# Two-layer MoE kernel: a shared weight piece loaded ahead of the zero prefill, group widths in steps of 8, small third blocks over four column tiles

## The chip, the cores and the metric

One core of one Trainium2 chip runs the whole program. The metric is the device time of one execution in microseconds (us), lower is better. The kernel before takes 1109.2 us (median of three runs, 1108.84 to 1109.54).

## The reference

The input is x of shape (4, 512, 16, 16): 1024 tokens of 512 channels. Two layers follow each other; each is a channel mixer ("conv") and a mixture of experts ("ffn"), both added to x. The change touches the first ffn and the loads that lie around the first conv.

```python
e1 = relu(w1 @ xf + b1); e2 = relu(w2 @ xf + b2)          # first conv: attention over 256 positions
assembly = relu(w3 @ xf + b3)
attn = softmax(einsum('ndi,ndj->nij', e1, e2))
y = alpha * einsum('ncj,nij->nci', xf, attn) + assembly
...
probs = softmax(x @ router_weight)                        # first ffn: 16 experts, 4 for each token
top_vals, top_idx = top_k(probs, 4)
gate, up = split(einsum('th,ehi->eti', x, gate_up_proj))  # 512 -> 2 * 1024
expert_out = einsum('eti,eih->eth', silu(gate) * up, down_proj)
routed = einsum('te,eth->th', aff, expert_out)
shared = (silu(x @ shared_gate_w) * (x @ shared_up_w)) @ shared_down_w
...
x * sigmoid(...)                                          # second conv, then a second, quantised ffn: 8 experts
```

## The kernel before, in words

Each engine has one program written out by hand; semaphores alone order them. SP issues almost all loads from one queue, in program order.

**The first part.** The first conv runs in eight steps of 128 tokens. In step i, TensorE (PE) forms the scores of step i + 1 (`scores`), transposes the attention of step i (`attention_T`), forms the assembly (`assemble`, L1756) and multiplies attention by values (`attend`, L1782). VectorE (DVE) takes the row maximum (`row_max`, L1052), adds the assembly and mixes (`mix`, L1061). ScalarE (ACT) runs `soft` (exp, L737) and `attT_out` (a copy, L744), which `attend` waits for. Between these steps ACT and DVE also turn the six 1 MB pieces of the shared expert's weights from float32 into two float16 halves: ACT writes the high half (`shared_hi`, L718), DVE the low half (`shared_lo`, L1040, which counts `s_cv0`). There are five staging buffers (`stage`, NSTG = 5), so the sixth piece, number 5, goes into the first one after piece 0 has been converted (`s_cv0 >= 1`). In ACT's order `shared_hi(5)` stands in step 3, behind `attT_out(3)` and ahead of `soft(5)` and `attT_out(4)`. SP's order is: pieces 0 to 4, six small parameter loads, a prefill of the whole DRAM table `xs_rows` from one row of SBUF, the wait on `s_cv0`, piece 5. The end of the prefill (`s_zx`) is waited for by ACT ahead of the row copies of the second shared window and by POOL ahead of the scatter of rows.

**The expert windows.** PE then works through 20 windows: four of 256 tokens with the shared expert's weights, then the 16 routed experts, sorted by their number of rows on the chip. The window at rank r has a fixed width `SIZES[r]`; its rows stand in `xs_rows` from `BASES[r]` on. An expert with more rows than its width would send the rest to a loop of extra 128-row tiles behind the windows. Here "rank r" is the r-th routed window, from 0. In a window PE does
- the gate and up products (`gate_up`, L1860): 192 matmuls whose moving operand has as many columns as the window is wide. They are in four quarters. Widths up to 256 take two 128-row chunks of the hidden dimension in a unit (`per_piece` 1), wider ones take one (`per_piece` 2).
- behind the second, third and fourth quarter, the transposes of the next window's row blocks (`rows_T`, L1850): blocks of up to 128 rows, three for widths over 256, else two. They wait for the load of those rows (`xs`).
- the down products: 24 matmuls of 512 columns for each full block (`down_k`, L1870). The last block, where it has at most 64 rows, takes `down_pair` (L1880): two of the eight chunks at a time, in the upper and the lower 64 output partitions. ACT then copies the lower half to `rtb` (L832), and DVE adds both (L1299) and scales (L1300). Full blocks are scaled by DVE alone (L1303).

During a window ACT and DVE prepare the next expert's weights. Behind each quarter stand `silu` (ACT L776), `h_value` (DVE L1250), `h_high` (ACT L783, L786) and `h_low` (DVE L1259, L1263) of its units, and then the conversion of one piece: `convert` (ACT L805) and `split_lo` (DVE L1270, which counts `s_lo`). Pieces 4 and 5 follow behind the fourth quarter. SP loads each piece five pieces ahead, once `s_lo` says that its buffer is free. The rows of the window after the next stand in SP's order between the pieces 4 and 5 of that window, so they are issued when the last piece of the next window has been split.

POOL adds each finished block to the DRAM table `acc_rows` by an indirect DMA, one at a time.

Of the kernel before, what the change touches and what calls it, by code (L numbers as in the profile page):

```python
# [5 lines left out]
ALU = mybir.AluOpType  # L6
# [7 lines left out]
P = 128  # L14
# [4 lines left out]
def metaformer_kernel(nc, x, cw1, cb1, cw2, cb2, cw3, cb3, alpha, lnw, rw, gup, dwn, shg, shu, shd,  # L19
                      cfc, bnw, bnb, Wg, Wd, Ng, Nd, sWg, sWd, sNg, sNd, gnw, Wgate, Wsg, out):  # L20
    NB, C, IH, IW = x.shape
# [9 lines left out]
    KD = I0 // P  # L31
# [17 lines left out]

    SWIN = 256  # L50
    NSW = T // SWIN
    SIZES = (320, 304, 304, 304, 288, 272, 272, 272, 256, 256, 256, 256, 240, 240, 240, 224)
    assert len(SIZES) == E0 and max(SIZES) <= 320
    BASES = [sum(SIZES[:r]) for r in range(E0)]
    OVB = -(-sum(SIZES) // P) * P
# [5 lines left out]
    blocks = [[(b, min(P, n - b)) for b in range(0, n, P)] for n in wide]  # L61
# [10 lines left out]
    with ExitStack() as ctx:  # L72
# [7 lines left out]
        bank = [ps[:, i, :] for i in range(8)]  # L80
# [17 lines left out]
        rtb = sb("rtb", [P, C], F32)  # L98
# [77 lines left out]
        xbf_t = xbs[:, :, :].rearrange("p t n -> p (t n)").bitcast(F32)  # L176
# [12 lines left out]
        def hT(n):  # L189
            return hT_f.bitcast(F16)[:, 0:2 * KD * n].rearrange("p (k h n) -> p k h n", h=2, n=n)  # L190
# [214 lines left out]
        def slots_used(w, b):  # L405

            return sum(len(blocks[v]) > b for v in range(NSW, w + 1))

        def halves_before(w):

            return sum(blocks[v][-1][1] <= P // 2 for v in range(NSW, w))

        def slot_before(w, b):

# [25 lines left out]
        def _(sp):  # L440
# [32 lines left out]
            for c in range(NSTG):  # L473
                load_shared(c)
            sp.dma_start(cfc_s[:, :, :], cfc.rearrange("(c p) k -> p c k", p=P)).then_inc(s_par1, 16)
            sp.dma_start(bn_s[:, 0, :], bnw.rearrange("(c p) -> p c", p=P), allow_slow_non_contiguous=True).then_inc(s_par1, 16)
            sp.dma_start(bn_s[:, 1, :], bnb.rearrange("(c p) -> p c", p=P), allow_slow_non_contiguous=True).then_inc(s_par1, 16)
            sp.dma_start(gnw_s[:, :], gnw.rearrange("(c p) -> p c", p=P), allow_slow_non_contiguous=True).then_inc(s_par1, 16)
            sp.dma_start(wcat[:, :, 0:E1], Wgate.rearrange("(c p) e -> p c e", p=P)).then_inc(s_par1, 16)
            sp.dma_start(wcat[:, :, E1:E1 + 1], Wsg.rearrange("(c p) e -> p c e", p=P), allow_slow_non_contiguous=True).then_inc(s_par1, 16)  # L480
            sp.wait_ge(s_zr, 1)
            sp.dma_start(xs_dram.rearrange("(t p) n -> p t n", p=P),
                         zrow.bitcast(I32).unsqueeze(1).to_broadcast([P, XROWS // P, XW // 2])).then_inc(s_zx, 16)
            sp.wait_ge(s_cv0, 1)
            load_shared(5)

            sp.wait_ge(s_ord, 1)
            for w in range(NSW, NWIN):
# [209 lines left out]
        def _(act):  # L698
# [109 lines left out]
            def window(w, first):  # L808

                for q in range(4):  # L810
                    first(2 * q)
                    for u in range(q * per_piece[w], (q + 1) * per_piece[w]):
                        silu(w, u)
                        if u == q * per_piece[w]:
                            first(2 * q + 1)
                        h_high(w, u)
                    if w + 1 < NWIN and w + 1 != NSW and 1 <= q < len(blocks[w + 1]) + 1:
                        rows_in(w + 1, q - 1)
                    if NSW <= w + 1 < NWIN:
                        convert(w + 1, q)  # L820
                if w + 1 == NSW:
                    for b in range(len(blocks[NSW])):
                        rows_in(NSW, b)
                if NSW <= w + 1 < NWIN:
                    convert(w + 1, 4)
                    convert(w + 1, 5)
                if w >= NSW and blocks[w][-1][1] <= P // 2:
                    b, m = len(blocks[w]) - 1, blocks[w][-1][1]
                    act.wait_ge(s_down, block0[w + 1])
                    if halves_before(w):  # L830
                        act.wait_ge(s_osb, block0[w] - block0[NSW])
                    act.copy(rtb[0:m, :], bank[4 + b][P // 2:P // 2 + m, :]).then_inc(s_half, 1)  # L832

            def never(at):
                pass
# [154 lines left out]
        def _(dve):  # L990
            step = [0]

            def link(ins):
                step[0] += 1
                ins.then_inc(s_dstep, 1)
                dve.wait_ge(s_dstep, step[0])
# [288 lines left out]
            def keep(w, b):  # L1285
# [9 lines left out]
                    dve.wait_ge(s_ost, 16 * slot_before(w, b))  # L1295
                dve.wait_ge(s_slot, block0[w] + b + 1 - block0[NSW])
                if m <= P // 2:
                    dve.wait_ge(s_half, halves_before(w) + 1)
                    link(dve.tensor_tensor(rtb[0:m, :], rtb[0:m, :], bank[4 + b][0:m, :], ALU.add))  # L1299
                    dve.tensor_scalar(osb[0:m, b, :], rtb[0:m, :], pw[0:m, w % 3, b:b + 1], 1.0 / WSCALE,  # L1300
                                      ALU.mult, ALU.mult).then_inc(s_osb, 1)
                    return
# [407 lines left out]
        def _(pe):  # L1710
# [160 lines left out]
                                     start=(kk == 0 and hh == 0 and wh == 0), stop=(kk == KD - 1 and hh == 1))  # L1871
                return last

            def down_pair(to, par, k2, b0, m, n):

                for hh, wh in ((0, 0), (0, 1), (1, 0)):
                    for j in range(2):
                        kk = k2 + j
                        n0 = 4 * CH + kk * C
                        last = pe.matmul(to[j * (P // 2):j * (P // 2) + m, :], hT(n)[:, kk, hh, b0:b0 + m],  # L1880
                                         wbuf[:, par, wh, n0:n0 + C], start=(k2 == 0 and hh == 0 and wh == 0),
                                         stop=(k2 == KD - 2 and hh == 1))
                return last

            def converted(w, c):
# [6 lines left out]
            def window(w, between):  # L1892
# [22 lines left out]
                    pe.wait_ge(s_osb, block0[w] - block0[NSW])  # L1915
                for b, (b0, m) in enumerate(blocks[w]):
                    if w >= NSW and m <= P // 2:
                        for k2 in range(0, KD, 2):
                            last = down_pair(bank[4 + b], par, k2, b0, m, n)
                        last.then_inc(s_down, 1)  # L1920
                        continue
                    for kk in range(KD):
# [203 lines left out]
```

## Time and profile before

| | |
|---|---|
| median of 3 runs | 1109.2 us |
| the profiled execution | 1109.65 us, of which its span is 1107.9 us |
| PE busy | 896.8 us (81% of the span) |
| DVE busy | 670.8 us (61%) |
| ACT busy | 514.4 us (46%) |
| POOL busy | 201.1 us (18%) |
| chain that ended last | PE 57%, DVE 16%, DMA 8%, issue 6%, ACT 6%, POOL 3%, unknown queue 3% |
| mean granted clock of PE | 0.873 |

The busy shares are means over stages. The first 145 us are the first conv, then come the shared windows, the routed windows (280.7 to 845 us), and the second layer. The chain that ended last is the series of instructions and waits, followed back from the end, in which each step was released by the one before it.

### The profile page before, as it was taken

The numbers are of one execution on the slowest core, as the hardware profiler recorded it, in microseconds if no ns is written. First come the engines' busy times: TensorE is split into PE (matmuls) and PEld (weight loads), VectorE is DVE, ScalarE is ACT, GpSimd is POOL, SyncE is SP. The second block draws the span as 40 slices with busy tenths as digits, with TensorE's granted clock in tenths as the row PEclk, the third lists the DMA queues.
The fourth block names the chain that finished last, engine by engine and source line by source line (L and its number), as shares of the span: only waits on it lengthen the run. The fifth ranks groups of instructions, "written<-read, shape, count | busy, mean of one in ns | idle before, by whom it ended". The sixth has DMA issues, their size and how long they took to land.

```text
span 1107.9 us, 16231 instructions
## 1 busy us (share of the span) xinstructions
PE 896.8 (81%) x6131; PEld 614.4 (55%) x6135; DVE 670.8 (61%) x1286; ACT 514.4 (46%) x657; POOL 201.1 (18%) x199
## 2 busy tenths in 40 slices
PE   6863899999899999999999999999995223724653
PEld 4321477777556666766677677788783112701211
DVE  5352646835556566566656666556651886777973
ACT  4511241124546445455544555645442797425651
POOL 2000001066001110111111100011111000447554
PEclk8986889999999999999999999999998555656665
DMA  9994000544864765677567776677745354024128
GB/s 336 317 368 149 0 1 1 190 177 169 285 215 135 224 199 180 180 225 221 163 201 229 225 242 207 209 242 244 225 135 150 115 184 168 1 76 152 39 76 190
DMA packets 136786, 195.18 MB, mean 176 GB/s; under 512 B 10017, under 2 KB 85921, under 8 KB 136450
## 3 DMA queue, kind: packets, MB, share of 16 engines
q1 hardware_dynamic: 124544, 163.48, 44.6%
q0 software_dynamic: 11184, 30.33, 10.5%
q8 instruction: 51, 0.84, 0.3%
q10 hardware_dynamic: 978, 0.30, 0.1%
q14 instruction: 29, 0.24, 0.1%
HBM read 145.88 MB, written 48.20 MB: 175 GB/s over the span
## 4 chain that ended last, share of the span: by engine, by line
PE 57%; DVE 16%; DMA 8%; issue 6%; ACT 6%; POOL 3%; another core or an unknown queue 3%; SPq 1%; DVEq 0%; ACTq 0%; POOLq 0%
PE ps L1860 32%; PE ps L1870 15%; DMA xbs<-xs_rows 3%; DVE wbuf L1270 2%; ACT wbuf L805 2%; DMA area<-n_L_ffn_shared_up_w_dram 2%; PE ps L1880 2%; PE ps L1850 2%; PE ps L1782 2%; POOL xg_rows L670 1%; PE ps L1756 1%; DMA area<-og_rows,back 1%; DMA acc_rows<-xbs,slot 1%; POOL area L694 1%
## 5 line engine op out<-in xcount | busy, mean ns | idle before, releaser
L1860 PE MATMUL ps<-area,wbuf 128*128 128x256 f16 (+6 forms) x3840 | 449.3, 278 | 1.1 <-ACT area L795 1.1
L1860 PEld LDWEIGHTS ps<-area,wbuf 128*128 128x128 f16 x3840 | 375.0, 98 | 67.9 <-issue 3.4
L1270 DVE SCALAR_TENSOR_TENSOR wbuf<-area,wbuf 128x2048 f16<-128x2048 f32 x96 | 217.2, 2290 | 109.7 <-ACT wbuf L805 109.7
L1870 PE MATMUL ps<-wbuf,area 128*128 128x512 f16 (+2 forms) x960 | 211.2, 379 | 0.1
L805 ACT ACTIVATE wbuf<-area 128x2048 f16<-128x2048 f32 x96 | 179.9, 1905 | 0.0
L615 POOL DMA_INDIRECT acc_rows<-xbs,slot x40 | 65.5, 1638 | 513.2 <-DVE xbs L1303 348.2
L1870 PEld LDWEIGHTS ps<-wbuf,area 128*128 128x128 f16 (+2 forms) x960 | 96.0, 101 | 106.0 <-DVE area L1259 0.6
L1250 DVE SCALAR_TENSOR_TENSOR hbuf<-ps,sil 128x512 f32<-128x512 f32 (+6 forms) x112 | 61.5, 549 | 80.0 <-PE ps L1860 79.8
L776 ACT ACTIVATE sil<-ps 128x512 f32<-128x512 f32 (+6 forms) x112 | 53.8, 481 | 93.6 <-PE ps L1860 93.4
L783 ACT CAST area<-hbuf 128x512 f16<-128x512 f32 (+2 forms) x48 | 29.1, 607 | 124.5 <-DVE hbuf L1250 124.5
L786 ACT CAST area<-hbuf 128x304 f16<-128x304 f32 (+3 forms) x64 | 27.8, 435 | 99.6 <-DVE hbuf L1250 99.6
L1259 DVE TENSOR_TENSOR area<-hbuf,area 128x512 f16<-128x512 f32 (+2 forms) x48 | 34.4, 716 | 33.0 <-ACT area L783 33.0
L1263 DVE TENSOR_TENSOR area<-hbuf,area 128x304 f16<-128x304 f32 (+3 forms) x64 | 29.7, 463 | 32.1 <-ACT area L786 32.1
L795 ACT COPY area<-ps 128x1024 f16<-128x1024 f16 (+6 forms) x48 | 42.9, 894 | 9.0 <-PE ps L1850 8.9
L606 POOL DMA_INDIRECT xs_rows<-xbs,dest x32 | 36.4, 1137 | 58.1 <-DVE dest L1240 48.7
L1782 PE MATMUL ps<-wbuf 128*128 128x512 f32 x32 | 20.1, 760 | 30.7 <-ACT wbuf L744 30.7
L2050 PE MATMUL ps<-identb,area 128*128 128x128 bf16 x64 | 8.2, 270 | 36.3 <-DVE area L1639 36.3
L598 POOL TENSOR_TENSOR wbuf<-wbuf,tri 128x2048 f32<-128x2048 f32 x1 | 4.5, 4517 | 163.8 <-DVE wbuf L1146 163.8
L1850 PE MATMUL ps<-ident,xbs 128*128 128x128 f16 (+6 forms) x384 | 27.6, 214 | 7.5 <-DMA xbs<-xs_rows 6.3
L2061 PE MATMUL ps<-wbuf,area 128*128 128x512 bf16 x61 | 26.3, 574 | 7.1 <-ACT area L935 6.9
L2050 PEld LDWEIGHTS ps<-identb,area 128*128 128x128 bf16 x64 | 4.7, 116 | 48.9 <-DVE area L1639 48.9
L2002 PE MATMUL ps<-wbuf,ones 128*128 128x60 f32 x16 | 5.5, 445 | 30.7 <-DVE wbuf L1465 30.7
(346 smaller groups left out, 985.5 us busy)
## 6 DMA issues: line engine op xcount, KB each, us to landing
area<-_L_ffn_gate_up_proj_dram SPq DMA_DIRECT2D x128, 512.0 KB, 4.5
area<-in_L_ffn_down_proj_dram SPq DMA_DIRECT2D x32, 1024.0 KB, 7.2
xs_rows<-area SPq DMA_DIRECT2D x1, 17457.0 KB, 52.5
area<-in_L_ffn_Wg_dram SPq DMA_DIRECT2D x8, 1024.0 KB, 5.6
xbs<-xs_rows SPq DMA_DIRECT2D x28, 264.5 KB, 9.0
area<-in_L_ffn_Wd_dram SPq DMA_DIRECT2D x8, 512.0 KB, 6.6
acc_rows<-rtb POOLq DMA_DIRECT2D x1, 2304.0 KB, 15.3
wbuf<-in_x_dram SPq DMA_DIRECT2D x4, 512.0 KB, 5.9
```

Of the source, the lines that this page charges most:

```text
L606: pool.indirect_dma_start(xs_dram, bass.IndirectOffsetOnAxis(dest[:, k, i:i + 1], 0), xbs[:, i, :].bitcast(I32), None).then_inc(s_scat, 16)
L615: pool.indirect_dma_start(acc_dram, bass.IndirectOffsetOnAxis(slot[0:m, w % 3, b:b + 1], 0), osb[0:m, b, :], None, compute_op=ALU.add).the ...
L776: act.activation(sil[:, g % 2, 0:n], bank[2 * (g % 2)][:, 0:n], ACT.Silu, scale=1.0 / WSCALE)\
L795: act.copy(xT(w % 2, wide[w])[:, :, b0:b0 + m], src[:, :, 0:m]).then_inc(s_xTs, 1)
L805: act.activation(wbuf[:, (w - NSW + 1) % 2, 0, c * CH:(c + 1) * CH], stage[:, n % NSTG, :], ACT.Copy, scale=WSCALE).then_inc(s_hi, 1)
L1250: dve.scalar_tensor_tensor(out=hbuf[:, g % 2, 0:n], in0=bank[2 * (g % 2) + 1][:, 0:n], scalar=1.0 / WSCALE, in1=sil[:, g % 2, 0:n], op0=AL ...
L1259: dve.tensor_tensor(at[:, :, 1, :], hbuf[:, g % 2, 0:2 * n].rearrange("p (k n) -> p k n", k=2), at[:, :, 0, :], ALU.subtract).then_inc(s_h ...
L1270: dve.scalar_tensor_tensor(out=wbuf[:, at, 1, c * CH:(c + 1) * CH], in0=stage[:, n % NSTG, :], scalar=WSCALE, in1=wbuf[:, at, 0, c * CH:(c ...
L1782: last = pe.matmul(bank[6][:, :], attT[:, i % 2, j, :], xnT[:, n * TPI + j, :], start=(j == 0), stop=(j == TPI - 1))
L1850: last = pe.transpose(to[:, j * (P // 2):j * (P // 2) + m // 2].bitcast(F16), src, ident16[0:m, 0:m])
L1860: last = pe.matmul(to[:, j * n:(j + 1) * n], wbuf[:, par, wh, n0:n0 + P], xT(at, n)[:, xh * CC + k, :], start=first, stop=(k == CC - 1 and ...
L1870: last = pe.matmul(to[0:m, :], hT(n)[:, kk, hh, b0:b0 + m], wbuf[:, par, wh, n0:n0 + C], start=(kk == 0 and hh == 0 and wh == 0), stop=(kk ...
```

## The change

Three edits stand in it. Piece 5 of the shared expert is issued ahead of three of the small loads and of the prefill. The 16 widths, all multiples of 16 before, become multiples of 8; their sum goes from 4304 to 4184, and the prefilled table from 66 to 65 tiles of 128 rows. And a last block of at most 32 rows takes four chunks at a time, in four groups of 32 output partitions; ACT then copies three of the four partial sums, and DVE makes three additions instead of one.

```diff
-    SIZES = (320, 304, 304, 304, 288, 272, 272, 272, 256, 256, 256, 256, 240, 240, 240, 224)
+    SIZES = (312, 304, 304, 296, 280, 272, 272, 264, 248, 240, 240, 240, 240, 232, 224, 216)
...
+        def parts_of(m):
+            return 4 if m <= P // 4 else 2 if m <= P // 2 else 1
...
+        partial = [rtb[:, :], xbf_t[:, 3136:3136 + C], xbf_t[:, 3136 + C:3136 + 2 * C]]
...
+            sp.wait_ge(s_cv0, 1)
+            load_shared(5)
             sp.dma_start(gnw_s[:, :], gnw.rearrange("(c p) -> p c", p=P), allow_slow_non_contiguous=True).then_inc(s_par1, 16)
...
             sp.dma_start(xs_dram.rearrange("(t p) n -> p t n", p=P),
                          zrow.bitcast(I32).unsqueeze(1).to_broadcast([P, XROWS // P, XW // 2])).then_inc(s_zx, 16)
-            sp.wait_ge(s_cv0, 1)
-            load_shared(5)
...
-                    act.copy(rtb[0:m, :], bank[4 + b][P // 2:P // 2 + m, :]).then_inc(s_half, 1)
+                    for j in range(1, parts_of(m)):
+                        p0 = j * (P // parts_of(m))
+                        act.copy(partial[j - 1][0:m, :], bank[4 + b][p0:p0 + m, :]).then_inc(s_half, 1)
...
-                    dve.wait_ge(s_half, halves_before(w) + 1)
-                    link(dve.tensor_tensor(rtb[0:m, :], rtb[0:m, :], bank[4 + b][0:m, :], ALU.add))
+                    for j in range(1, parts_of(m)):
+                        dve.wait_ge(s_half, halves_before(w) + j)
+                        link(dve.tensor_tensor(rtb[0:m, :], partial[j - 1][0:m, :],
+                                               bank[4 + b][0:m, :] if j == 1 else rtb[0:m, :], ALU.add))
...
-                    for j in range(2):
+                    for j in range(parts):
                         kk = k2 + j
...
-                        for k2 in range(0, KD, 2):
-                            last = down_pair(bank[4 + b], par, k2, b0, m, n)
+                        for k2 in range(0, KD, parts_of(m)):
+                            last = down_parts(bank[4 + b], par, k2, parts_of(m), b0, m, n)
```

SP's queue between piece 4 of the shared expert and the first routed piece, before: `shared_down` are the pieces 4 and 5, `xs_rows<-area` is the prefill.

```order
L455 DMA area<-in_L_ffn_shared_down_w_dram 128x4x512
L475 DMA cfc_s<-in_L_conv_cfc_w_dram 128x4x3
L476 DMA bn_s<-in_L_conv_bn_w_dram 128x4x1
L477 DMA bn_s<-in_L_conv_bn_b_dram 128x4x1
L478 DMA gnw_s<-in_L_ffn_gate_norm_w_dram 128x4x1
L479 DMA wcat<-in_L_ffn_W_gate_dram 128x4x8
L480 DMA wcat<-in_L_ffn_W_shared_gate_dram 128x4x1
L482 DMA xs_rows<-area 128x66x529
L455 DMA area<-in_L_ffn_shared_down_w_dram 128x4x512
```

The same place of SP's queue in the changed program (its lines stand 6 further down).

```order
L461 DMA area<-in_L_ffn_shared_down_w_dram 128x4x512
L481 DMA cfc_s<-in_L_conv_cfc_w_dram 128x4x3
L482 DMA bn_s<-in_L_conv_bn_w_dram 128x4x1
L483 DMA bn_s<-in_L_conv_bn_b_dram 128x4x1
L461 DMA area<-in_L_ffn_shared_down_w_dram 128x4x512
L486 DMA gnw_s<-in_L_ffn_gate_norm_w_dram 128x4x1
L487 DMA wcat<-in_L_ffn_W_gate_dram 128x4x8
L488 DMA wcat<-in_L_ffn_W_shared_gate_dram 128x4x1
L490 DMA xs_rows<-area 128x65x529
```

Piece 5 moved past three small loads and the prefill, which is one tile of 128 rows shorter.

DVE around the end of the window at rank 6 (width 272 in both), before: two full blocks (L1303), the last block (L1299, L1300), then the first unit of the window at rank 7.

```order
L1270 SCALAR_TENSOR_TENSOR wbuf<-area,wbuf 128x2048 x3
L1303 TENSOR_SCALAR xbs<-ps,pw 128x512 x2
L1299 TENSOR_TENSOR rtb<-rtb,ps 16x512
L1300 TENSOR_SCALAR xbs<-rtb,pw 16x512
L1250 SCALAR_TENSOR_TENSOR hbuf<-ps,sil 128x272
L1263 TENSOR_TENSOR area<-hbuf,area 128x272
```

The same place of DVE's program in the changed kernel.

```order
L1278 SCALAR_TENSOR_TENSOR wbuf<-area,wbuf 128x2048 x3
L1313 TENSOR_SCALAR xbs<-ps,pw 128x512 x2
L1308 TENSOR_TENSOR rtb<-rtb,ps 16x512
L1308 TENSOR_TENSOR rtb<-xbs,rtb 16x512 x2
L1310 TENSOR_SCALAR xbs<-rtb,pw 16x512
L1258 SCALAR_TENSOR_TENSOR hbuf<-ps,sil 128x264
L1271 TENSOR_TENSOR area<-hbuf,area 128x264
```

Two more additions stand ahead of the next window's first unit, and that unit is 8 columns narrower.

## Rows read from the trace of the kernel before

**Rows 1.** Busy time by stretch: PE, PEld, DVE, ACT, POOL; clock, DMA, GB/s.

```profile
63.00:97.00 34.00, 11.19 (x27) 4.12 (x25) 10.71 (x26) 1.27 (x4) 0.00 (x0) 0.68 0.98 339
```

**Rows 2.** Chain that ended last, first conv: start us, us, what.

```profile
66.63 29.90 another core or an unknown queue
```

**Rows 3.** ACT's timeline, first conv: start us, us, line, operation [idle before, releaser].

```profile
66.27 0.36 ACT L744 COPY wbuf<-ps 128x256 f32<-128x256 f32 x1
96.55 1.91 ACT L718 ACTIVATE wbuf<-area 128x2048 f16<-128x2048 f32 x1 [29.92 <-DMA area<-L_ffn_shared_down_w_dram]
98.37 0.46 ACT L737 ACTIVATE wbuf<-ps,nmx 128x256 f32<-128x256 f32 x1
```

**Rows 4.** PE's timeline, first conv and first shared window.

```profile
59.33 1.98 PE L1782 MATMUL ps<-wbuf 128*128 128x512 f32 x4
...
73.07 1.12 PE L1757 MATMUL ps<-area,ones 1*128 1x512 f32 x2
99.23 3.61 PE L1782 MATMUL ps<-wbuf 128*128 128x512 f32 x4 [25.04 <-ACT wbuf L744]
...
161.16 0.61 PE L1850 MATMUL ps<-ident,xbs 128*128 128x128 f16 x8
```

**Rows 5.** DVE's timeline, first conv.

```profile
30.80 2.29 DVE L1040 SCALAR_TENSOR_TENSOR wbuf<-area,wbuf 128x2048 f16<-128x2048 f32 x1 [9.74 <-ACT wbuf L718]
...
75.13 0.42 DVE L1052 TENSOR_REDUCE nmx<-ps 128x1 f32<-128x256 f32 x1
...
102.94 0.75 DVE L1061 SCALAR_TENSOR_TENSOR res<-ps,sm,res 128x512 f32<-128x512 f32 x1 [26.53 <-PE ps L1782]
```

**Rows 6.** SP's timeline, the queue around the prefill (time of the issue).

```profile
35.88 1.90 SPq L477 DMA_DIRECT2D bn_s<-in_L_conv_bn_b_dram  x1
...
41.58 0.51 SPq L482 DMA_DIRECT2D xs_rows<-area  x1
```

**Rows 7.** DMA issues, the prefill: count, KB each, median us to landing.

```profile
xs_rows<-area SPq DMA_DIRECT2D x1, 17457.0 KB, 52.5
```

**Rows 8.** PE's timeline, window at rank 6 (width 272), start of rank 7.

```profile
518.66 11.29 PE L1860 MATMUL ps<-area,wbuf 128*128 128x272 f16 x96
...
541.90 0.35 PE L1850 MATMUL ps<-ident,xbs 16*128 16x16 f16 x8
542.19 10.53 PE L1870 MATMUL ps<-wbuf,area 128*128 128x512 f16 x48
552.65 2.76 PE L1880 MATMUL ps<-wbuf,area 128*16 128x512 f16 x24
555.35 11.29 PE L1860 MATMUL ps<-area,wbuf 128*128 128x272 f16 x96
```

**Rows 9.** PE's timeline, ranks 11 (width 256) and 12 (240), start of 13.

```profile
689.40 10.64 PE L1860 MATMUL ps<-area,wbuf 128*128 128x256 f16 x96
...
721.69 10.00 PE L1860 MATMUL ps<-area,wbuf 128*128 128x240 f16 x96
732.63 0.62 PE L1850 MATMUL ps<-ident,xbs 128*128 128x128 f16 x8 [0.93 <-DMA xbs<-xs_rows]
...
753.68 10.00 PE L1860 MATMUL ps<-area,wbuf 128*128 128x240 f16 x96
```

**Rows 10.** Waits from 586 to 842 us: us in total, times, longest.

```profile
PE ps L1850 <- DMA xbs<-xs_rows: 3.2, 4, 0.9
```

**Rows 11.** DVE's timeline: last block of rank 6, last pieces in ranks 7, 11, 12.

```profile
556.16 0.68 DVE L1299 TENSOR_TENSOR rtb<-rtb,ps 16x512 f32<-16x512 f32 x1 [0.34 <-ACT rtb L832]
...
584.33 6.70 DVE L1270 SCALAR_TENSOR_TENSOR wbuf<-area,wbuf 128x2048 f16<-128x2048 f32 x3 [1.37 <-ACT wbuf L805]
...
715.90 6.69 DVE L1270 SCALAR_TENSOR_TENSOR wbuf<-area,wbuf 128x2048 f16<-128x2048 f32 x3 [1.12 <-ACT wbuf L805]
...
747.65 6.70 DVE L1270 SCALAR_TENSOR_TENSOR wbuf<-area,wbuf 128x2048 f16<-128x2048 f32 x3 [1.15 <-ACT wbuf L805]
```

**Rows 12.** ACT's timeline, copy of the last block of rank 6.

```profile
555.46 0.58 ACT L832 COPY rtb<-ps 16x512 f32<-16x512 f32 x1 [4.08 <-PE ps L1880]
```

More of the change, by code:

```diff
@@ L407, in slots_used @@
             return sum(len(blocks[v]) > b for v in range(NSW, w + 1))
+        def parts_of(m):
+            return 4 if m <= P // 4 else 2 if m <= P // 2 else 1
         def halves_before(w):
-            return sum(blocks[v][-1][1] <= P // 2 for v in range(NSW, w))
+            return sum(parts_of(blocks[v][-1][1]) - 1 for v in range(NSW, w))
+        partial = [rtb[:, :], xbf_t[:, 3136:3136 + C], xbf_t[:, 3136 + C:3136 + 2 * C]]
         def slot_before(w, b):
@@ L1872, in down_k, with down_parts @@
                 return last
-            def down_pair(to, par, k2, b0, m, n):
+            def down_parts(to, par, k2, parts, b0, m, n):
                 for hh, wh in ((0, 0), (0, 1), (1, 0)):
-                    for j in range(2):
+                    for j in range(parts):
                         kk = k2 + j
                         n0 = 4 * CH + kk * C
-                        last = pe.matmul(to[j * (P // 2):j * (P // 2) + m, :], hT(n)[:, kk, hh, b0:b0 + m],
+                        p0 = j * (P // parts)
+                        last = pe.matmul(to[p0:p0 + m, :], hT(n)[:, kk, hh, b0:b0 + m],
                                          wbuf[:, par, wh, n0:n0 + C], start=(k2 == 0 and hh == 0 and wh == 0),
-                                         stop=(k2 == KD - 2 and hh == 1))
+                                         stop=(k2 == KD - parts and hh == 1))
                 return last
```

## The prediction

> **What bounds the kernel now.** I read the chain that ended last first, because the busy shares of the page mix stages with different limits. PE holds most of that chain, so the question is where PE waits and where it is full.
>
> In the first conv it waits. From 63 to 97 us PE is busy for 11.19 us of 34, at a mean granted clock of 0.68 of full speed [rows 1], and one link of 29.90 us stands in the chain there [rows 2]. The chain can't name it; ACT's timeline can. ACT ends the copy of step 3 at 66.63 and starts the high half of the last shared piece at 96.55, after 29.92 us of idle time that ends with the landing of `shared_down` [rows 3]. That is piece 5. Behind it in ACT's order stand the exponential and the copy that `attend` of step 4 needs, so PE, which finished its assembly at 73.07 + 1.12 = 74.19, starts `attend` at 99.23, 25.04 us later [rows 4]. Piece 5 lands late because it is issued behind the prefill, which goes out at 41.58 [rows 6] and takes 52.5 us to land [rows 7], to 94.1.
>
> In the wide routed windows PE is full. At rank 6 its groups follow each other without idle time, from 518.66 to 555.35, 36.69 us [rows 8]. In the windows of at most 256 rows it almost is: small waits for the next window's rows stand ahead of the first transposes, 3.2 us in total [rows 10], one of them 0.93 us in rank 12 [rows 9].
>
> **The change, part by part.** The sum is made against the profiled execution, 1109.65 us; the median of the runs shown is 0.45 us below it.
>
> *Piece 5 ahead of the prefill.* SP now waits for `s_cv0` behind the `bn_b` load, whose issue ends at 35.88 + 1.90 = 37.78 [rows 6]. DVE's first low half ended at 30.80 + 2.29 = 33.09 [rows 5], so the new wait is over before SP comes to it. Queued behind it are three small loads, which only the second layer uses, and the prefill. At the prefill's rate 1 MB takes 1024 x 52.5 / 17457 = 3.1 us [rows 7]; even with 15 us more for issue and queue it lands by 56, and ACT comes to it at 66.63 [rows 3]. Now the next late thing sets PE's start. ACT converts piece 5 until 68.5, and then the exponential of step 5 waits for its row maximum, which DVE ends at 75.13 + 0.42 = 75.55 [rows 5]; DVE's work ahead of that waits for nothing that moves. From the start of that exponential to PE's start of `attend` went 99.23 - 98.37 = 0.86 us [rows 3, 4], so PE starts at about 76.45. Its four matmuls took 3.61 us after the long idle time and 1.98 us in step 2 without one [rows 4]; a wait of 2.3 us is left, so I bound them by these two. DVE goes on at 102.94 now [rows 5], 0.1 us behind PE's end; it will at 78.5 to 80.2. What follows is a chain over PE, DVE and ACT with all data present, and moves as a whole. **Gain 22.8 to 24.4, taken 23.6 us.** It costs the prefill at most the 3.1 us of piece 5, less 0.8 us for the tile it lost: it ends near 97. Its first user is the row copy behind the transposes that stand at 161.16 now [rows 4] and would at 137.6. That cover is 40 us; with it gone each us would count.
>
> *Narrower windows.* The first 96 matmuls take 11.29 us at 272 columns, 10.64 at 256 and 10.00 at 240 [rows 8, 9]: 0.0405 and 0.040 us for a column, so 0.08 us for the 192 of a window. Before, even and odd multiples of 16 columns cost the same; no row shows a multiple of 8, and I take the same slope. The widths lose 120 columns: **9.6 us**, of which 80 columns, 6.4 us, lie in ranks 8 to 14. Down products don't shorten, since their moving operand has 512 columns whatever the block.
>
> *Four column tiles.* Blocks of 24, 16, 16 and 8 rows occur at ranks 4 to 7. The 24 matmuls of the last block take 555.35 - 552.65 = 2.70 us with two tiles; a full block's matmul takes (552.65 - 542.19) / 48 = 218 ns [rows 8], so 24 of them one by one would take 5.23 us: two tiles run 1.94 times as fast. Four would at best take 5.23 / 4 + 0.09 = 1.40 us, the 0.09 being the pair's own loss, and at worst the 2.70 of now. Issue is no limit before that: eight transposes with 16 columns take 0.29 us (541.90 to 542.19), 36 ns for each with its weight load, and the four-tile rate needs 55. I take 1.45, near the lower end, as the two tiles came within 0.09 of theirs: 1.25 us each, **5.0 us** (bounds 0 and 5.2).
>
> The Trainium skill (TensorE: Matmul & The Clock Gate, Measured speedup vs the span model) has 2.38 times for three column tiles; the same efficiency would make an estimate of 3.2 times for four, 1.65 us, 4.2 us in all and a sum 0.8 us later. Its section The mechanism says that weight loads overlap running matmuls only where the row groups differ, which column tiles' don't, and so speaks against a gain. The pair's 112 ns per matmul [rows 8] already disagree with a strict reading; four tiles are in no row.
>
> What it adds: two ACT copies of 0.58 us [rows 12], at a place where ACT had idled 4.08 us before the first one; and two DVE additions of some 0.7 us each [rows 11]. POOL's adding of the block starts 1.4 us later, with nothing of PE behind it.
>
> *What the shorter windows uncover.* The rows for the window after the next are issued when DVE has split the next expert's last piece. Call C the time from a window's start to the end of that split, P the window's length on PE, G the time to the first transposes. Rank 11: C = 715.90 + 6.69 - 689.40 = 33.19 and P = 32.29 [rows 9, 11]. Then in rank 12 PE was ready for the transposes at 731.70 (G = 10.01) and they ran at 732.63 [rows 9]: 10.04 us behind the split's end at 722.59. So a window waits W = C + 10.04 - P - G, with C and P of the window before it. C falls by 0.53 from 256 to 240 columns (rank 12: 747.65 + 6.70 - 721.69 = 32.66), P without its wait by 1.23 (31.99 - 0.93 = 31.06) and G by 0.64: narrowing raises W, and a wait in one window lengthens P and lowers the next one's. At rank 7, C is 584.33 + 6.70 - 555.35 = 35.68 [rows 8, 11], about 35.4 at 264, and P becomes 36.69 - 0.29 (no third transposes) - 0.64 - 1.25 = 34.5. From there the formula gives, for ranks 8 to 14, W = 0.6, 0.7, 0.95, 0.7, 0.95, 1.0 and 1.6: 6.5 us where there were 3.2, **3.3 us given back**. Ahead of rank 8 the formula gives nothing. But DVE starts the next window late behind the four-tile blocks: its splits end 0.2 us after PE's window, then come two full blocks, then three additions and a scaling, some 0.7 us each, so that the next first unit, wanted 2.8 us into the window (24 of the 96 matmuls), starts past 4. PE doesn't need it until the up products of the third unit, at 7, but the conversions shift by 0.4 to 0.8 us and with them the rows in ranks 7 and 8: **1.2 us more**. Bounds of this term: nothing, if rows land faster as DMA has less to carry, and 6.4 us, if ranks 8 to 14 keep their length.
>
> **Sum**: 23.6 + 9.6 + 5.0 - 3.3 - 1.2 = 33.7 us. 1109.65 - 33.7 = 1075.95, on the median's footing **1075.5 us**.
>
> **The rivals.**
> - *Four tiles are no faster than two* (weight loads of tiles with one row group in series): 1075.5 + 5.0 = 1080.5. For it: no row has four. Against: 36 ns for a weight load with its transpose.
> - *ACT and DVE become the bound*: the chain of six conversions, which at width 240 takes C = 32.66 against PE's own 31.06, eats all of the 80 columns in ranks 8 to 14 and delays ranks 5 to 7 too: 6.4 - 3.3 plus about 2 more, 1080.6. Against: rank 12's splits end at 754.35, only 0.7 us into rank 13 [rows 9, 11], whose first conversion stands a quarter of gate and up products (5 us) later.
> - *The early piece buys nothing*, because another wait holds step 4 (the edit doesn't do what it says): 1075.5 + 23.6 = 1099.1. Against: the row maximum at 75.55 is the latest other input that the timelines show.
> - *Slower: a group overflows its width.* The kernel then runs an extra tile behind the windows, nothing beside it. Bound from rows: six pieces at the prefill's rate, 6 x 3.1 = 19; six splits of 2.24 and a first conversion of 1.9, 15; half of the 21 us of gate and up products at 256 columns, half of it beside that, 5; down 10.5. Some 50 us: 1125. It decides from one row too many. The counts that I worked out from the reference's inputs, sorted, run from 306 down to 215 and fit all 16 widths, the last by one row.
>
> **How the numbers follow.** My forecast, with its own range of 1070 to 1079, has a chance of 0.78; four tiles without gain 0.10; the conversion chain as the bound 0.05; no gain from the early piece 0.05; overflow 0.02. The bounds give 1109.2 - 24.4 - 9.6 - 5.2 = 1070.0 with no growth of waits and 1109.2 - 22.8 - 9.6 + 6.4 = 1083.2 with no gain from tiles and the waits at their worst. The range is 1070 to 1083, which leaves out the last two rivals and some of the unknown slope. About 0.2% is what a measurement tells from no change; all cases but overflow are beyond it: faster 0.97, same 0.01, slower 0.02.
>
> **What would show it.** In the first conv: ACT's conversion of piece 5 at about 66.6 without idle time ahead, PE's wait for step 4 down to about 2.3 us, the first gate and up products 23 to 24 us earlier. In the routed windows: 96 matmuls at 264 columns in about 10.97 us; the last blocks at ranks 4 to 7 in about 1.45 us; waits for rows in ranks 8 to 14 of some 7 us in all, the largest in rank 14. Wrong would be: the front's gain given back at the prefill's end, 2.7 us in the last blocks, or waits above 10 us.

## The result, and the profile after

The changed kernel takes 1076.74 us (median of four runs, 1073.96 to 1079.84) against 1109.02 for the kernel before: a ratio of 0.9713, with an interval of 0.9682 to 0.9743, or 28.5 to 35.3 us faster. The profiled execution took 1077.73 us, 31.9 less than the profiled one of before; its span is 1075.9.

ACT's timeline of the changed kernel, first conv, answers to [rows 3]; the columns are the same.

```profile
67.86 0.36 ACT L750 COPY wbuf<-ps 128x256 f32<-128x256 f32 x1
68.11 1.92 ACT L724 ACTIVATE wbuf<-area 128x2048 f16<-128x2048 f32 x1
77.17 0.47 ACT L743 ACTIVATE wbuf<-ps,nmx 128x256 f32<-128x256 f32 x1 [7.14 <-DVE nmx L1060]
```

The conversion of piece 5 now follows the copy of step 3 without idle time, and the next thing that ACT waits for is the row maximum. PE's timeline shows what that is worth, and a loss ahead of it.

```profile
38.74 6.39 PE L1766 MATMUL ps<-area,wbuf 128*128 128x512 f32 x8
...
74.65 1.12 PE L1767 MATMUL ps<-area,ones 1*128 1x512 f32 x2
78.05 3.38 PE L1792 MATMUL ps<-wbuf 128*128 128x512 f32 x4 [2.27 <-ACT wbuf L750]
...
90.55 3.78 PE L1792 MATMUL ps<-wbuf 128*128 128x512 f32 x4 [2.81 <-ACT wbuf L750]
```

PE's wait for step 4 fell from 25.04 us [rows 4] to 2.27. But everything from 45 us on stands 1.6 us later than before: the first assembly took 6.39 us, where it took 4.73 before.

The issues of piece 5 and the prefill by SP, and their landing (KB each, median us to landing):

```profile
37.75 1.36 SPq L461 DMA_DIRECT2D area<-L_ffn_shared_down_w_dram  x1
...
42.04 0.51 SPq L490 DMA_DIRECT2D xs_rows<-area  x1
```

```profile
xs_rows<-area SPq DMA_DIRECT2D x1, 17192.5 KB, 50.4
...
area<-L_ffn_shared_down_w_dram SPq DMA_DIRECT2D x2, 1024.0 KB, 8.8
```

The prefill goes out 0.5 us later than before and ends at 92.4, 1.7 us earlier than before [rows 6, 7], where the prediction had it end near 97. No engine waits for it.

PE's timeline in the routed windows answers to [rows 8, 9]; here are the last blocks of ranks 4 and 6, each with the first 96 matmuls of the next rank.

```profile
456.80 1.48 PE L1891 MATMUL ps<-wbuf,area 128*24 128x512 f16 x24
458.21 11.29 PE L1870 MATMUL ps<-area,wbuf 128*128 128x272 f16 x96
...
527.59 1.47 PE L1891 MATMUL ps<-wbuf,area 128*16 128x512 f16 x24
529.00 10.97 PE L1870 MATMUL ps<-area,wbuf 128*128 128x264 f16 x96
```

The four-tile blocks take 1.41 us from start to start (527.59 to 529.00) where two tiles took 2.70, and 96 matmuls at 264 columns take the 10.97 us of the forecast slope. Against single matmuls (24 of 218 ns, 5.23 us, from [rows 8]) four tiles run 3.7 times as fast. The waits for rows, in the windows from rank 8 on, grew:

```profile
574.91 0.62 PE L1860 MATMUL ps<-ident,xbs 128*128 128x128 f16 x8 [0.76 <-DMA xbs<-xs_rows]
...
607.90 0.62 PE L1860 MATMUL ps<-ident,xbs 128*128 128x128 f16 x8 [1.62 <-DMA xbs<-xs_rows]
...
639.94 0.62 PE L1860 MATMUL ps<-ident,xbs 128*128 128x128 f16 x8 [0.98 <-DMA xbs<-xs_rows]
...
671.19 0.62 PE L1860 MATMUL ps<-ident,xbs 128*128 128x128 f16 x8 [0.19 <-DMA xbs<-xs_rows]
...
704.17 0.62 PE L1860 MATMUL ps<-ident,xbs 128*128 128x128 f16 x8 [1.82 <-DMA xbs<-xs_rows]
...
736.13 0.62 PE L1860 MATMUL ps<-ident,xbs 128*128 128x128 f16 x8 [1.25 <-DMA xbs<-xs_rows]
...
767.17 0.62 PE L1860 MATMUL ps<-ident,xbs 128*128 128x128 f16 x8 [1.00 <-DMA xbs<-xs_rows]
```

They come to 7.6 us where there were 3.2 [rows 10]. DVE's timeline behind rank 7's four-tile block shows the rest of that chain, to be read beside [rows 11].

```profile
557.80 6.70 DVE L1278 SCALAR_TENSOR_TENSOR wbuf<-area,wbuf 128x2048 f16<-128x2048 f32 x3 [1.38 <-ACT wbuf L811]
564.41 1.41 DVE L1313 TENSOR_SCALAR xbs<-ps,pw 128x512 f32<-128x512 f32 x2
565.73 0.67 DVE L1308 TENSOR_TENSOR rtb<-rtb,ps 8x512 f32<-8x512 f32 x1
566.43 1.39 DVE L1308 TENSOR_TENSOR rtb<-xbs,rtb 8x512 f32<-8x512 f32 x2
```

The last split ends at 564.50, 0.7 us after rank 8 began on PE (563.81), and the additions last until 567.8.

By stage, from the starts of the windows on PE in each profile (us; the last column is from rank 15's start to the end of the span: that window and the second layer):

| kernel | to rank 0 | rank 0 | ranks 1 to 7 | ranks 8 to 14 | rest |
|---|---|---|---|---|---|
| before | 280.73 | 45.48 | 265.43 | 225.41 | 290.9 |
| changed | 260.07 | 44.95 | 258.79 | 223.70 | 288.4 |
| e1_piece | 256.85 | 45.36 | 265.44 | 225.43 | 293.3 |
| e2_widths | 279.10 | 45.16 | 263.78 | 223.68 | 292.2 |
| e3_tiles | 278.81 | 47.63 | 260.32 | 227.12 | 290.4 |
| e4_rows | 257.82 | 40.43 | 258.76 | 218.44 | 289.3 |
| e6_queue | 261.70 | 45.51 | 265.44 | 225.43 | 290.7 |
| e8_rows_pairs | 256.81 | 41.91 | 263.85 | 218.45 | 290.7 |
| e9_rows_widths | 259.31 | 41.61 | 260.32 | 222.73 | 290.5 |
| e10_late | 257.74 | 41.12 | 258.79 | 215.75 | 287.9 |
| e11_before_rows | 281.04 | 42.41 | 265.43 | 222.72 | 293.2 |
| e12_rows3 | 256.66 | 39.90 | 258.77 | 214.76 | 291.8 |

The columns of ranks 1 to 7 and 8 to 14 repeat to 0.03 us where nothing in them changed. Rank 0 doesn't: with the same width and early rows it took 40.43 us in e4_rows and 41.91 in e8_rows_pairs. The first and the last column scatter by some 3 and 5 us, so a difference of 1 or 2 us between two totals says little by itself.

### The profile page after: what moved, and what is told of

It is laid out like the page before. It is cut to its first block, busy times and chain, and to the rows that moved or that the text cites. A ratio compares the mean times of both kernels' runs of the same rounds, so it can differ in the third digit from the quotient of the medians.

```text
span 1075.9 us, 16259 instructions
## 1 busy us (share of the span) xinstructions
PE 884.5 (82%) x6135; PEld 613.9 (57%) x6135; DVE 673.5 (63%) x1294; ACT 516.7 (48%) x665; POOL 200.0 (19%) x199
## 4 chain that ended last, share of the span: by engine, by line
PE 51%; DVE 18%; DMA 10%; ACT 8%; issue 7%; POOL 4%; SPq 1%; DVEq 0%; ACTq 0%; POOLq 0%
PE ps L1870 27%; PE ps L1880 13%; DMA xbs<-xs_rows 5%; DVE wbuf L1278 4%; ACT wbuf L811 4%; DMA area<-n_L_ffn_shared_up_w_dram 2%; PE ps L1792 2%; PE ps L1766 2%; PE ps L1860 2%; PE ps L1891 2%; POOL xg_rows L676 1%; DVE hbuf L1258 1%; DMA acc_rows<-xbs,slot 1%; POOL area L700 1%; DMA area<-og_rows,back 1%
## 5 line engine op out<-in xcount | busy, mean ns | idle before, releaser
L1870 PE MATMUL ps<-area,wbuf 128*128 128x256 f16 (+11 forms) x3840 | 439.9, 276 | 1.1 <-ACT area L801 1.1
L1880 PE MATMUL ps<-wbuf,area 128*128 128x512 f16 (+5 forms) x960 | 211.5, 379 | 0.4 <-DVE area L1271 0.3
L1880 PEld LDWEIGHTS ps<-wbuf,area 128*128 128x128 f16 (+5 forms) x960 | 98.6, 104 | 103.9 <-DVE area L1271 1.3
L1258 DVE SCALAR_TENSOR_TENSOR hbuf<-ps,sil 128x512 f32<-128x512 f32 (+11 forms) x112 | 60.6, 541 | 69.2 <-PE ps L1870 68.9
L782 ACT ACTIVATE sil<-ps 128x512 f32<-128x512 f32 (+11 forms) x112 | 53.0, 473 | 87.6 <-PE ps L1870 87.5
L789 ACT CAST area<-hbuf 128x512 f16<-128x512 f32 (+5 forms) x48 | 28.6, 595 | 123.1 <-DVE hbuf L1258 123.1
L1267 DVE TENSOR_TENSOR area<-hbuf,area 128x512 f16<-128x512 f32 (+5 forms) x48 | 33.7, 701 | 32.4 <-ACT area L789 32.4
L1271 DVE TENSOR_TENSOR area<-hbuf,area 128x304 f16<-128x304 f32 (+5 forms) x64 | 29.4, 459 | 31.8 <-ACT area L792 31.8
L801 ACT COPY area<-ps 128x1024 f16<-128x1024 f16 (+11 forms) x48 | 42.1, 877 | 10.0 <-PE ps L1860 9.9
L1860 PE MATMUL ps<-ident,xbs 128*128 128x128 f16 (+11 forms) x384 | 27.1, 211 | 12.0 <-DMA xbs<-xs_rows 10.8
L1766 PE MATMUL ps<-area,wbuf 128*128 128x512 f32 x64 | 31.6, 640 | 0.0
```

The lines of the kernel that those rows point to most:

```text
L782: act.activation(sil[:, g % 2, 0:n], bank[2 * (g % 2)][:, 0:n], ACT.Silu, scale=1.0 / WSCALE)\
L801: act.copy(xT(w % 2, wide[w])[:, :, b0:b0 + m], src[:, :, 0:m]).then_inc(s_xTs, 1)
L1258: dve.scalar_tensor_tensor(out=hbuf[:, g % 2, 0:n], in0=bank[2 * (g % 2) + 1][:, 0:n], scalar=1.0 / WSCALE, in1=sil[:, g % 2, 0:n], op0=AL ...
L1267: dve.tensor_tensor(at[:, :, 1, :], hbuf[:, g % 2, 0:2 * n].rearrange("p (k n) -> p k n", k=2), at[:, :, 0, :], ALU.subtract).then_inc(s_h ...
L1766: pe.matmul(bank[4 + i % 2][:, :], xc[:, c, i * P:(i + 1) * P], w3T[c], start=(c == 0), stop=False)
L1860: last = pe.transpose(to[:, j * (P // 2):j * (P // 2) + m // 2].bitcast(F16), src, ident16[0:m, 0:m])
```

## The experiments

Each was timed beside the kernel before on the same chip, and some on other occasions than others. So where two experiments are compared by their medians, the difference of their ratios to the kernel before stands beside it. Where an edit isn't shown whole, "..." marks what is left out.

**Piece 5 alone** (e1_piece: the kernel before with SP's order of the changed one).

```diff
+            sp.wait_ge(s_cv0, 1)
+            load_shared(5)
             sp.dma_start(gnw_s[:, :], ...
...
-            sp.wait_ge(s_cv0, 1)
-            load_shared(5)
```

> The kernel before with piece 5 alone issued ahead of the prefill; widths and last blocks as before. My theory (queue order): piece 5 lands long before ACT comes to it, PE's wait for step 4 falls from 25.0 to about 2.3 us, and everything behind moves as a whole: 20.5 to 24 us faster than before, the first gate and up products 20.5 to 24 us earlier, routed windows with the same lengths. The changed kernel reached 21.4 us at step 4, less than the forecast 23.6, since the matmuls of its first assembly ran longer at a lower granted clock (6.39 against 4.73 us). Rival (the piece itself slows the first steps): the first assembly takes 6.4 us here too and in every run that has the piece early. If instead it is the clock's own timing, it lies anywhere from 4.7 to 6.4 us in runs with and without the early piece.

Measured: 1088.17 us, ratio 0.9814 (0.9798 to 0.9829), 20.6 us faster than before. PE's timeline:

```profile
38.73 3.60 PE L1756 MATMUL ps<-area,wbuf 128*128 128x512 f32 x8
...
75.25 3.62 PE L1782 MATMUL ps<-wbuf 128*128 128x512 f32 x4 [2.28 <-ACT wbuf L744]
```

The wait, 2.28 us, is that of the changed kernel, but the first assembly took 3.60 us with piece 5 as early as there. So the piece doesn't slow it. Over all twelve profiles this assembly took 3.60 to 6.39 us: 4.73, 5.34, 5.29, 6.14 and 5.35 where piece 5 was late, 6.39, 3.60, 5.27, 3.60, 5.89, 5.14 and 3.60 where it was early. The granted clock of the stretch goes with it: here for 40 to 45 us (PE, PEld, DVE, ACT, POOL; clock, DMA, GB/s) before,

```profile
40.00:45.00 5.00, 5.00 (x10) 1.70 (x10) 0.36 (x1) 1.25 (x1) 0.00 (x0) 0.89 0.55 142
```

in the changed kernel,

```profile
40.00:45.00 5.00, 5.00 (x7) 1.69 (x5) 0.00 (x0) 1.17 (x1) 0.00 (x0) 0.56 1.05 285
```

and in this run.

```profile
40.00:45.00 5.00, 5.00 (x12) 1.73 (x10) 0.92 (x3) 1.11 (x1) 0.00 (x0) 1.00 1.01 286
```

PE is busy in all three, and had short idle times before 38.8 in all three. The DMA traffic is as heavy here as in the changed kernel (286 and 285 GB/s) and the clock is full here, so the traffic alone isn't the reason either. The clock came back from its lower to its full level at another time, from run to run; what sets that time was not tried.

**The prefill in another queue** (e6_queue: the kernel before; SP's order as it was, the prefill issued by ACT).

```diff
-            sp.dma_start(xs_dram.rearrange("(t p) n -> p t n", p=P), ...
             shared_hi(0)
             act.wait_ge(s_par, 16 * 6)
+            act.wait_ge(s_zr, 1)
+            act.dma_start(xs_dram.rearrange("(t p) n -> p t n", p=P), ...
```

> The kernel before with SP's order as it was (piece 5 last) but the prefill issued from ACT's queue, behind ACT's conversion of piece 0. It asks whether piece 5 came late because it stood behind the prefill in one queue, or because the prefill takes the bandwidth. My theory (queue order): the DMA engines serve both queues in turn, piece 5 lands by about 50 to 55 us although the prefill runs, PE's wait at step 4 falls from 25 to about 2.3 us, and the kernel is 20 to 24 us faster than before, as with piece 5 moved. Rival (bandwidth): piece 5 lands only near the prefill's end at 94 us, and the time stays as before.

Measured: 1089.96 us, ratio 0.9822 (0.9798 to 0.9845). ACT's timeline:

```profile
28.96 0.49 ACTq L720 DMA_DIRECT2D xs_rows<-area  x1
...
76.71 1.91 ACT L715 ACTIVATE wbuf<-area 128x2048 f16<-128x2048 f32 x1 [9.37 <-DMA area<-L_ffn_shared_down_w_dram]
```

The prefill's issue here (us to landing), and three of SP's:

```profile
xs_rows<-area ACTq DMA_DIRECT2D x1, 17457.0 KB, 61.5
```

```profile
35.65 8.28 SPq L476 DMA_DIRECT2D bn_s<-in_L_conv_bn_w_dram  x1
43.97 5.24 SPq L477 DMA_DIRECT2D bn_s<-in_L_conv_bn_b_dram  x1
...
58.27 2.83 SPq L455 DMA_DIRECT2D area<-L_ffn_shared_down_w_dram  x1
```

In the kernel before, piece 5's issue was:

```profile
42.13 40.49 SPq L455 DMA_DIRECT2D area<-L_ffn_shared_down_w_dram  x1
```

Piece 5 landed at 76.7, while the prefill ran until 28.96 + 61.5 = 90.5. Issued at 58.3, it took 18.4 us, not the 54.4 from its issue at 42.1 to its landing in the kernel before, where the issue alone held SP for 40.5 us. So it was chiefly the queue that held it, and not the bandwidth. I had it landing by 55 and PE waiting 2.3 us, and that missed: SP's six small loads took from 35.0 to 58.3 us to issue (32.6 to 41.6 before), so that piece 5 came to its issue late, and PE still waited 4.49 us. The Trainium skill (DMA: Bandwidth & Descriptors, Queues, rings and completion order) has each DMA engine taking turns between the queue rows that it has work for; this run agrees, as piece 5 landed 13.8 us ahead of the fill that was issued before it.

**The widths alone** (e2_widths). The kernel before with the new line of `SIZES`.

> The kernel before with the new widths alone. My theory (fixed 10.04 us from DVE's last split to the rows' landing): 120 columns less give 9.6 us back on PE, waits for rows in ranks 8 to 14 grow from 3.2 to 5.9 us: 6.9 us faster, with waits that alternate between about 0.3 and 1.3 us. Rival (columns are what counts, the waits stay): 9.6 us faster. Rival (ACT and DVE are the bound in narrow windows): ranks 8 to 14 together as long as before, 3.2 us faster.

Measured: 1106.18 us, ratio 0.9975 (0.9964 to 0.9987): 2.8 us faster, where I expected 6.9. Waits of PE for rows grew by more than I had (to 5.9 us), here two of six from rank 9 on, 7.8 us in all:

```profile
631.30 0.62 PE L1850 MATMUL ps<-ident,xbs 128*128 128x128 f16 x8 [1.62 <-DMA xbs<-xs_rows]
...
663.78 0.62 PE L1850 MATMUL ps<-ident,xbs 128*128 128x128 f16 x8 [1.42 <-DMA xbs<-xs_rows]
```

They don't alternate as the formula has it. Between the last split and the transposes that waited lie 10.3, 10.8, 10.3, 10.6, 10.6 and 9.6 us, not the fixed 10.04 that I had taken. By time alone the rival (conversions as the bound, 3.2 us) is the closer one, so this run can't decide between them; e9_rows_widths does.

**Four tiles alone** (e3_tiles). The kernel before with `parts_of`, `down_parts`, the copies and the additions of the change.

> The kernel before with the four column tiles alone, at its old widths: last blocks of 32, 16, 16 and 16 rows at ranks 4 to 7. My theory: each of the four takes 1.41 us instead of 2.70, and the added copies and additions are hidden: 5.2 us faster, at most 0.5 us of it given back as a wait for rows at rank 8. Rival (what ACT and DVE do more delays the next window): 3 us faster or less, with waits of PE for hidden values at the windows behind the four blocks.

Measured: 1108.03 us, ratio 0.998 (0.9966 to 0.9994): 2.2 us faster, the rival's number. But the rival's reason is not there: no PE wait for hidden values stands in the routed windows. Ranks 1 to 7 got 5.1 us shorter, all that the tiles promised; ranks 8 to 14 got 1.7 us longer, by waits for rows, the first of them at a window that had none before.

```profile
597.88 0.62 PE L1861 MATMUL ps<-ident,xbs 128*128 128x128 f16 x8 [0.46 <-DMA xbs<-xs_rows]
...
631.30 0.62 PE L1861 MATMUL ps<-ident,xbs 128*128 128x128 f16 x8 [1.04 <-DMA xbs<-xs_rows]
```

Rank 0 took 2.15 us longer too, with nothing changed in it: it waited 4.06 us for rows instead of 3.09, and the 48 matmuls behind that took 9.16 us instead of 8.01; the granted clock of the 15 us from 293 on was 0.77, where it was 0.89 in the kernel before.

**The rows ahead of piece 4** (e4_rows), in the changed kernel.

```diff
-                    if c == 5:
+                    if c == (5 if r == 0 else 4):
                         for b, (b0, m) in enumerate(blocks[w]):
```

> The changed kernel with one more move in SP's queue: the rows of each routed window but the first are issued ahead of its piece 4 instead of ahead of its piece 5, that is when DVE has split piece 4 and not piece 5 of the window before. My theory (the rows come late because they are issued behind the last split and behind a 1 MB piece): rows land 4 to 6 us earlier, the waits for rows in ranks 8 to 14, 7.6 us in the changed kernel, go to nothing, and the kernel is 6 to 8 us faster than the changed one, with rank 0's wait of 3.2 us smaller too. Rival (the DMA engines are the limit there, whatever the order): the rows land as late or piece 4 comes late in their stead, and nothing is gained. Rival (the chain of conversions is the next bound): PE then waits for ACT and DVE at the same windows, and 2 us or less is gained.

Measured: 1067.54 us, ratio to before 0.9636 (0.9621 to 0.9651), 9.2 us below the changed kernel's median (8.5 by the ratios). What PE waited for in the routed windows (us in total, times, longest), changed kernel first:

```profile
PE ps L1860 <- DMA xbs<-xs_rows: 10.8, 8, 3.2
...
PE ps L1880 <- DVE area L1271: 0.3, 1, 0.3
```

```profile
PE ps L1880 <- DVE area L1267: 2.5, 6, 0.9
...
PE ps L1860 <- DMA xbs<-xs_rows: 0.3, 1, 0.3
PE ps L1880 <- DVE area L1271: 0.3, 1, 0.3
```

Of 10.8 us of waits for rows 0.3 are left, and 2.5 us of another wait took their place (the next bound, and smaller than my rival had it). The gain is larger than the waits that went: rank 0 lost 2.9 us of wait and took 4.5 less, since PE without the wait stayed at its full clock. These are 15 us that begin near the end of that wait, in the changed kernel first (the clock is the third number from the end).

```profile
275.00:290.00 15.00, 13.84 (x102) 10.02 (x103) 6.52 (x12) 8.08 (x10) 0.00 (x0) 0.89 0.43 145
```

```profile
273.00:288.00 15.00, 15.00 (x116) 10.28 (x115) 8.33 (x14) 8.92 (x14) 0.00 (x0) 1.00 0.48 159
```

**The rows early, the old parts back**: e4_rows with two tiles in every last block (e8_rows_pairs, its edit below), and e4_rows with the old widths (e9_rows_widths).

```diff
-            return 4 if m <= P // 4 else 2 if m <= P // 2 else 1
+            return 2 if m <= P // 2 else 1
```

> The kernel of e4_rows (changed kernel, rows issued ahead of piece 4) with two column tiles instead of four in all last blocks. Alone the four tiles were worth only 2.2 us, though in the trace each block fell from 2.70 to 1.41 us. My theory: the rest was given back in waits for rows, so with the rows early the tiles are worth nearly all of 4 x 1.29 = 5.2 us: 4 to 5.2 us slower than e4_rows, 1071.5 to 1072.7 us. Rival (ACT and DVE's added work costs the rest): 2 to 3 us slower than e4_rows.

Measured: 1074.59 us, ratio 0.9696 (0.9674 to 0.9719), 7.0 us above e4_rows (6.7 by the ratios), more than the 5.2 I had at most. In the profile ranks 1 to 7 hold 5.09 of it and ranks 8 to 14 nothing (0.01); rank 0 took 1.5 us more with a wait of 1.84 us there, and the rest lies behind the windows, in the scatter. So with the rows early the tiles keep all of their 5.1 us.

> The kernel of e4_rows with the old widths. Alone the new widths were worth only 2.8 us of the 9.6 that their columns cost. My theory: the rest was given back in waits for rows and in the slower clock behind the long one at rank 0, so with the rows early the widths are worth 8 to 9.6 us: 1075.5 to 1077.2 us, the loss below 9.6 being the small waits for DVE's low halves of 0.3 to 0.9 us at the narrowest ranks of e4_rows. Rival (the conversions bind the narrow windows however the rows come): 3 to 4 us slower than e4_rows.

Measured: 1076.02 us, ratio 0.9693 (0.9673 to 0.9713), 8.5 us above e4_rows by the medians, 6.3 by the ratios. The first is inside what I expected, the second lies between that and the rival, and 1.5 us of the difference of the profiles stand ahead of rank 0, where no width acts. So the totals don't decide; the windows do. In ranks 8 to 14 the narrowing is worth 222.73 - 218.44 = 4.29 us of 6.4, where it was worth 1.73 with late rows. Of the 4.7 us that were lost there in e2_widths, late rows took 2.6, and 2.1 are lost with early rows too. The conversions account for 1.7 of these: 2.5 us of waits for DVE in e4_rows against 0.8 here. Both causes were there, the rows the larger.

**The rows early in the kernel before** (e11_before_rows: the edit of e4_rows alone).

> The kernel before with the rows issued ahead of piece 4 alone (widths, last blocks and piece 5 as before). My theory: the wait at rank 0 (3.1 us and the lower clock behind it, 45.5 us for the window where the kernels with early rows take 40.4 to 41.9) and the waits in ranks 8 to 14 (225.4 us, 222.7 with early rows at these widths) go: 6 to 7.5 us faster than before, and 15 us of the early piece's gain can't show. Rival: the early rows only pay where the windows have been narrowed, 3 us or less here.

Measured: 1102.39 us, ratio 0.9935 (0.9911 to 0.9959), 7.2 us faster; rank 0 at 42.41 and ranks 8 to 14 at 222.72 us, near what was expected, 5.8 us together. The wait was there before any window was narrowed, so most of the 9 us of e4_rows could have been had in the kernel before.

**The third conversion later** (e10_late), in e4_rows: the windows from rank 8 on convert and split the third piece behind the fourth unit.

```diff
                     if NSW <= w + 1 < NWIN:
-                        split_lo(w + 1, q)
+                        if w >= NSW + 8 and q == 3:
+                            split_lo(w + 1, 2)
+                        if w < NSW + 8 or q != 2:
+                            split_lo(w + 1, q)
```

ACT's `convert` moves likewise.

> The kernel of e4_rows with one move on ACT and DVE: in the windows from rank 8 on, the third conversion stands behind the fourth unit instead of ahead of it. In e4_rows PE waits 0.28 to 0.88 us there for the low half of the fourth unit, 2.8 us in all, which DVE makes behind the third split. My theory: these waits go, the last split ends later by some 1 us and the rows still land in time: 2 to 3 us faster than e4_rows. Rival: the rows or the next window's first hidden values come late instead, and the time stays or grows.

Measured: 1063.50 us, ratio to before 0.9595 (0.9573 to 0.9617), 4.0 us below e4_rows (4.5 by the ratios), more than the 2 to 3 expected; 2.7 of them stand in ranks 8 to 14. There the waits for the low halves are gone:

```profile
609.71 10.52 PE L1886 MATMUL ps<-wbuf,area 128*128 128x512 f16 x48
```

In e4_rows the same 48 matmuls stood in two pieces with the wait between them:

```profile
613.50 6.65 PE L1880 MATMUL ps<-wbuf,area 128*128 128x512 f16 x30 [0.28 <-DVE area L1267]
```

**The rows ahead of piece 3** (e12_rows3), in e10_late (4 becomes 3 in the edit of e4_rows).

> The kernel of e10_late with the rows one piece earlier still, ahead of piece 3. Waits for rows left in e10_late: 1.04 us at rank 0, 0.16 and 0.34 us at ranks 10 and 13. My theory: these three go and nothing else changes, 1 to 2 us faster than e10_late, within the scatter of the runs. Rival: pieces 3 and 4, now behind the rows, reach ACT late and the conversions slip: 1 us slower or more.

Measured: 1064.68 us, ratio 0.9595 (0.9571 to 0.9618), the same as e10_late, so the total doesn't show the 1 to 2 us that I expected. In the profile the last waits for rows went, rank 0 fell to 39.90 and ranks 8 to 14 to 214.76 us, 2.2 us together, and PE waited for conversions only once (0.28 us, at rank 7); the stage behind the windows took 3.9 us more there. e10_late and e12_rows3 are the fastest kernels here, some 45 us below the kernel before and 12 to 13 below the changed one.

## Why the prediction was right, and which term was mis-sized

- **The wait for piece 5** was read rightly: queue order (e6_queue), 2.27 us left where I had 2.3, the row maximum as the next input. Its cost to the prefill was not: I had it end near 97, it ended at 92.4. There was cover for either.
- **Its price was the term that missed**: 23.6 us (22.8 to 24.4) forecast; the first gate and up products started 20.6 us earlier in the changed kernel's profile, and e1_piece's runs were 20.6 us faster, though in its own profile these products started 24.0 us earlier. "A chain ... with all data present, and moves as a whole" failed as a sum: I moved the trace of one run rigidly. The first assembly came out 1.66 us longer in the changed run, the four matmuls of step 4 0.6 above my middle, those of step 5 0.8 longer than before, each at a lower clock (granted 0.55, 0.57 and 0.50 in these stretches). Over these profiles (e6_queue aside) the first gate and up products start at 144.3 us on average with the late piece (four profiles, 143.2 to 145.4) and at 122.2 with the early one (seven, 121.1 to 124.4): 22.1 us, so on average the term was 1.5 us too large.
- **The columns**: 0.08 us each, also at multiples of 8.
- **Four tiles**: 1.25 us each taken, 1.29 measured. The estimate of 1.65 from the Trainium skill (TensorE: Matmul & The Clock Gate, Measured speedup vs the span model) was too slow: 24 matmuls in 1.41 us are 59 ns each, weight load and all. The Trainium skill's rule that weight loads overlap running matmuls only where the row groups differ (same page, The mechanism) does not hold for these column tiles: four in one row group cost 59 ns a matmul, two 112, one 218 [rows 8]. In the last block of rank 6 the loading of weights (PEld) was busy for 0.97 us, and 24 matmuls of 218 ns, four at a time, make 1.31 us; one behind the other that would be 2.28 us, and the block took 1.41.

```profile
527.59 0.97 PEld L1891 LDWEIGHTS ps<-wbuf,area 128*16 128x16 f16 x24 [0.42 <-issue]
```

- **The waits for rows**: 3.3 + 1.2 = 4.5 us forecast as given back, 7.6 - 3.2 = 4.4 measured, with 0.3 more as a wait for DVE at rank 7. That the sum came out is in part luck: in single windows the formula missed by up to 0.9 us (0.95 against 1.82 at rank 12), since the time to landing varies by 1.6 us, and the largest wait stood at rank 12, not at rank 14. Nor do the two terms add as I had them: the waits grew by 4.6 us with the widths alone (7.8 in e2_widths), by 1.4 with the tiles alone (4.6 in e3_tiles), and by 4.4 with both.
- **Left out**: the wait of rank 0, 3.1 us before and 3.2 after, and the second layer, whose length I held fixed. "In the wide routed windows PE is full" was read off rank 6; at rank 0 the trace of before has this:

```profile
297.02 1.00 PE L1850 MATMUL ps<-ident,xbs 128*128 128x128 f16 x8 [3.09 <-DMA xbs<-xs_rows]
```

- **Luck in the total**: from rank 15's start on, the changed run took 2.5 us less, 0.64 of it from columns. Over the profiles this stage takes 287.9 to 293.3 us with no other edit in it; what sets that was not tried. Without these 1.8 us the changed run would have come out 3.6 us later than the sum of the working, still inside the range of 1070 to 1083. So the front's shortfall of 3.0 us was in part made up by a stage that the change doesn't touch.

## What to carry to other kernels

A load that an in-order engine needs soon must not be issued behind a long fill in the same queue; the fill is often the one with time to spare. When windows on the bound engine get shorter, look at once for what is timed by the window before, as a load that is issued when another engine finishes: here ranks 8 to 14 got 1.7 us shorter of the 6.4 that the narrowing saves there, and moving the issue by one place was worth 9 us, 7 of which it was worth in the kernel before too. And a saving that is there in the stage but not in the total is a sign to tabulate stages over several runs before the mechanism is doubted.

## What the runs showed of the hardware that was not expected

A short wait of PE costs more than its length when the clock falls behind it: rank 0 took 45.0 us with 3.2 us of wait and 40.4 with 0.3, so about 1.7 us on top. The same eight float32 matmuls, behind much the same short idle times, took between 3.60 and 6.39 us from run to run. And while a 17 MB fill from another queue was running, the issue of two 2 KB loads on SP took 8.3 and 5.2 us (1.9 each before). Behind the fill in the same queue, the issue of one 1 MB load held SP for 40.5 us.
